# Norms and the last stage of a graph network, run as pipelines over pieces of seven blocks

### Which function is being tuned?

```python
h = jnp.maximum(_layernorm(x, axis=-1), 0.0)          # first norm
# attention, for l in (0, 1), on the rows h:
#   agg = segment_sum(alpha * gate * base_msg, dst)
#   h = relu(agg + h @ W0_w[l] + W0_b[l])
x = x + h                                             # skip row
h = jnp.maximum(_layernorm(x, axis=-1), 0.0)          # second norm
neigh_mean = segment_sum(h[src], dst) / maximum(deg, 1.0)[:, None]
out = x + relu((h + neigh_mean) @ W + b)              # last stage
```

### What was edited?

The function of the norm is written anew. It works on 14 pieces of seven blocks, and each piece has its own load of rows. Mean and variance come from the raw statistics by a few small VectorE instructions, done for four pieces at a time. The shift, the scale and the ReLU of the norm become one ScalarE activation for each block. In the second norm the second layer's combine is taken in: VectorE scales, GpSimd adds the own rows, VectorE applies the ReLU and adds the skip rows in one instruction, and each piece is stored as it is done. The skip rows stay on chip in `C.skip` to the end, so the table `skip_tab` is gone. The last stage also works in pieces: VectorE scales, GpSimd adds the `h` rows, TensorE transposes groups of four and three blocks straight from `acc`, adds the bias by a matmul with a row of ones, and VectorE finishes a group with one instruction; the output is stored in pieces. In the diff the removed bodies, which stand above, and blank lines are left out.

```diff
@@ -428,95 +428,166 @@
             dve.tensor_scalar(ag[:, 1, :], goes, -NEG, NEG, ALU.mult, ALU.add).then_inc(last_ready, 1)
...
+def norm_rows(nc, C, tag, x, last):
     with ExitStack() as st:
         K = Kit(nc, st, tag)
+        per = 7
+        rounds = BLOCKS // per
+        spans = [(r, min(r + 4, rounds)) for r in range(0, rounds, 4)]
         stats = K.sb("stats", [P, BLOCKS, 6])
...
+        total = K.sb("total", [P, BLOCKS])
+        apart = K.sb("apart", [P, BLOCKS])
+        spread = K.sb("spread", [P, BLOCKS])
         dev = K.sb("dev", [P, BLOCKS])
         rstd = K.sb("rstd", [P, BLOCKS])
...
+        shift = K.sb("shift", [P, BLOCKS])
+        inv = K.sb("inv", [P, BLOCKS])
+        own = K.sb("own", [P, 4, per if last else 1, D])
+        skip = C.skip if last else K.sb("rows", [P, BLOCKS, D])
+        rows_in = [K.sem(f"rows_in{r}") for r in range(rounds)]
+        own_in = [K.sem(f"own_in{i}") for i in range(4)]
+        cleared = K.sem("cleared")
+        inverted = K.sem("inverted")
+        scaled = K.sem("scaled")
         added = K.sem("added")
+        joined = K.sem("joined")
         counted = K.sem("counted")
...
+        link = K.sem("link")
         shifted = K.sem("shifted")
         rooted = K.sem("rooted")
...
+        ready = K.sem("ready")
         clipped = K.sem("clipped")
         stored = K.sem("stored")
         acc = C.acc
         block = K.block()
+        own_v = C.own_tab.rearrange("(r i p) d -> r p i d", p=P, i=per)
+        h_v = C.h_tab.rearrange("(r i p) d -> r p i d", p=P, i=per)
+        def chunk(r):
+            return slice(r * per, (r + 1) * per)
         @block.gpsimd
         def _(pool):
...
+            pool.memset(skip[:, FULL_BLOCKS, :], 0.0).then_inc(cleared, 1)
+            if not last:
+                pool.memset(acc[:, FULL_BLOCKS:BLOCKS + 1, :], 0.0).then_inc(cleared, 1)
+                return
+            for r in range(rounds):
+                pool.wait_ge(scaled, r + 1)
+                pool.wait_ge(own_in[r % 4], 16 * (r // 4 + 1))
+                a = acc[:, chunk(r), 0:D]
+                pool.tensor_tensor(a, a, own[:, r % 4, :, :], ALU.add).then_inc(added, 1)
         @block.sync
         def _(sp):
...
+            def load(r):
+                blocks = min(per, FULL_BLOCKS - r * per)
+                at = r * per * P
+                if last:
+                    if r >= 4:
+                        sp.wait_ge(added, r - 3)
+                    sp.dma_start(own[:, r % 4, :, :], own_v[r]).then_inc(own_in[r % 4], 16)
+                if r == rounds - 1:
+                    sp.wait_ge(cleared, 1 if last else 2)
+                    sp.dma_start(skip[0:TAIL_NODES, FULL_BLOCKS, :], x[FULL_BLOCKS * P:NODES, :]
+                                 ).then_inc(rows_in[r], 16)
+                sp.dma_start(skip[:, r * per:r * per + blocks, :],
+                             x[at:at + blocks * P, :].rearrange("(i p) d -> p i d", p=P)).then_inc(rows_in[r], 16)
+            def store(r):
+                sp.wait_ge(clipped, r + 1)
+                sp.dma_start(h_v[r], acc[:, chunk(r), 0:D]).then_inc(stored, 16)
+            for r in range(rounds):
+                load(r)
+                if last and r >= 9:
+                    store(r - 9)
+            if last:
+                for r in range(rounds - 9, rounds):
+                    store(r)
+                sp.wait_ge(stored, 16 * rounds)
         @block.vector
         def _(dve):
...
+            links = [0]
+            def linked():
+                links[0] += 1
+                dve.wait_ge(link, links[0])
+            def scale(r):
+                a = acc[:, chunk(r), 0:D]
+                dve.tensor_tensor(a, a, inv[:, chunk(r)].unsqueeze(2).to_broadcast([P, per, D]), ALU.mult
+                                  ).then_inc(scaled, 1)
+            def measure(r):
+                dve.wait_ge(rows_in[r], 32 if r == rounds - 1 else 16)
+                if last:
                     dve.wait_ge(added, r + 1)
...
+                    s = skip[:, chunk(r), :]
+                    dve.scalar_tensor_tensor(out=s, in0=acc[:, chunk(r), 0:D], scalar=0.0, in1=s, op0=ALU.max,
+                                             op1=ALU.add).then_inc(joined, 1)
+                    dve.wait_ge(joined, r + 1)
+                for b in range(r * per, (r + 1) * per):
+                    dve.bn_stats(stats[:, b, :], skip[:, b, :]).then_inc(counted, 1)
+            def variance(n):
+                r0, r1 = spans[n]
+                bs = slice(r0 * per, r1 * per)
+                dve.wait_ge(counted, r1 * per)
+                dve.tensor_tensor(total[:, bs], stats[:, bs, 1], stats[:, bs, 4], ALU.add)
+                dve.scalar_tensor_tensor(out=spread[:, bs], in0=stats[:, bs, 2], scalar=float(D) * EPS,
+                                         in1=stats[:, bs, 5], op0=ALU.add, op1=ALU.add)
+                dve.tensor_tensor(apart[:, bs], stats[:, bs, 1], stats[:, bs, 4], ALU.subtract).then_inc(link, 1)
+                linked()
+                dve.scalar_tensor_tensor(out=apart[:, bs], in0=apart[:, bs], scalar=0.25, in1=apart[:, bs],
+                                         op0=ALU.mult, op1=ALU.mult).then_inc(link, 1)
+                linked()
+                dve.scalar_tensor_tensor(out=dev[:, bs], in0=spread[:, bs], scalar=1.0 / D, in1=apart[:, bs],
+                                         op0=ALU.mult, op1=ALU.add).then_inc(shifted, 1)
+            def factors(n):
+                r0, r1 = spans[n]
+                bs = slice(r0 * per, r1 * per)
+                dve.wait_ge(rooted, n + 1)
+                dve.reciprocal(rstd[:, bs], dev[:, bs]).then_inc(link, 1)
+                linked()
+                dve.scalar_tensor_tensor(out=shift[:, bs], in0=total[:, bs], scalar=-0.5, in1=rstd[:, bs],
+                                         op0=ALU.mult, op1=ALU.mult).then_inc(ready, 1)
+            if last:
+                dve.tensor_scalar(inv[:, :], acc[:, 0:BLOCKS, D], 1e-16, None, ALU.add).then_inc(inverted, 1)
+                dve.wait_ge(inverted, 1)
+                dve.reciprocal(inv[:, :], inv[:, :]).then_inc(inverted, 1)
+                dve.wait_ge(inverted, 2)
+                scale(0)
+                scale(1)
+            for n, (r0, r1) in enumerate(spans):
+                for r in range(r0, r1):
+                    measure(r)
+                    if last and r + 2 < rounds:
+                        scale(r + 2)
+                    if n and r == r0:
+                        factors(n - 1)
+                variance(n)
+            factors(len(spans) - 1)
         @block.scalar
         def _(act):
...
+            for n, (r0, r1) in enumerate(spans):
+                bs = slice(r0 * per, r1 * per)
+                act.wait_ge(shifted, n + 1)
+                act.activation(dev[:, bs], dev[:, bs], ACT.Sqrt).then_inc(rooted, 1)
+                act.wait_ge(ready, n + 1)
+                for r in range(r0, r1):
+                    for b in range(r * per, (r + 1) * per):
+                        row_out = act.activation(acc[:, b, 0:D], skip[:, b, :], ACT.Relu, scale=rstd[:, b:b + 1],
+                                                 bias=shift[:, b:b + 1])
+                    row_out.then_inc(clipped, 1)
 def split3(dve, scratch, src, hi, mid, lo, done):
@@ -1356,103 +1427,130 @@
 def finish(nc, C, w1, b1, out):
     with ExitStack() as st:
         K = Kit(nc, st, "f_")
+        per = 7
+        rounds = BLOCKS // per
+        groups = [(r, r * per + n, min(4, per - n)) for r in range(rounds) for n in range(0, per, 4)]
         w = K.sb("w", [P, D])
...
+        bias = K.sb("bias", [1, 4, D])
         inv = K.sb("inv", [P, BLOCKS])
...
+        h = K.sb("h", [P, 4, per, D])
+        xt = K.sb("xt", [P, 2, 4, P])
+        xt_ps = [K.ps(f"xt_ps{i}", [P, 4, P]) for i in range(2)]
+        out_ps = [K.ps(f"out_ps{i}", [P, 4, D]) for i in range(2)]
         loaded = K.sem("loaded")
...
+        h_in = [K.sem(f"h_in{i}") for i in range(4)]
         inverted = K.sem("inverted")
         scaled = K.sem("scaled")
...
+        mixed = K.sem("mixed")
         turned = K.sem("turned")
         copied = K.sem("copied")
         projected = K.sem("projected")
...
         finished = K.sem("finished")
         stored = K.sem("stored")
...
+        acc, skip = C.acc, C.skip
+        h_v = C.h_tab.rearrange("(r i p) d -> r p i d", p=P, i=per)
         block = K.block()
+        def chunk(r):
+            return slice(r * per, (r + 1) * per)
         @block.sync
         def _(sp):
+            def load(r):
+                if r >= 4:
+                    sp.wait_ge(mixed, r - 3)
+                sp.dma_start(h[:, r % 4, :, :], h_v[r]).then_inc(h_in[r % 4], 16)
+            def store(r):
+                blocks = min(per, FULL_BLOCKS - r * per)
+                at = r * per * P
+                sp.wait_ge(finished, 2 * r + 2)
+                sp.dma_start(out[at:at + blocks * P, :].rearrange("(i p) d -> p i d", p=P),
```

(152 more changed lines are left out.)

### What did one profiled run look like?

The page is one execution under the profiler, slowest core; times in us unless marked ns, Lnnn a source line. Parts: engine busy times, 40 slices in busy tenths (PEclk is TensorE's granted clock), DMA queues, the critical chain, the costliest instruction groups (busy, mean ns, idle before and its releaser), DMA issues. The chain is left out here.

```text
span 7604.8 us, 193645 instructions
## 1 busy us (share of the span) xinstructions
PE 5816.0 (76%) x46725; PEld 4891.0 (64%) x46725; DVE 4953.3 (65%) x19172; ACT 3888.9 (51%) x16071; POOL 4756.8 (63%) x5032
## 2 busy tenths in 40 slices
PE   1589999999999958999999999991455555555554
PEld 0278888888888827888888888881333333333332
DVE  3877878777877777787878787776333333333334
ACT  0368888888888835888888888883000000000002
POOL 0077676666676606777667677660677777777771
PEclk9999999999999979999999999995555555555556
DMA  5354444444444435444444444443211111111113
GB/s 127 97 156 150 146 146 149 149 147 145 149 149 148 131 114 155 150 147 146 149 149 148 145 150 149 148 146 102 78 53 53 53 53 53 53 53 53 53 53 110
DMA packets 650004, 895.06 MB, mean 118 GB/s; under 512 B 319407, under 2 KB 448343, under 8 KB 649943
## 3 DMA queue, kind: packets, MB, share of 16 engines
q0 software_dynamic: 214032, 548.99, 24.2%
q1 hardware_dynamic: 435911, 345.37, 15.4%
HBM read 824.77 MB, written 68.91 MB: 118 GB/s over the span
## 5 line engine op out<-in xcount | busy, mean ns | idle before, releaser
L930 POOL DMA_INDIRECT a_got<-source_tab,a_index x3328 | 3159.3, 949 | 1333.6 <-issue 947.6
L968 PE MATMUL a_z_ps<-rel_tabs,a_hot 128*128 128x256 bf16 x16640 | 2372.6, 273 | 58.5 <-DVE a_hot L1082 41.0
L1327 PE MATMUL s_sum_ps<-s_got,s_sel 128*128 128x129 f32 x3328 | 1148.8, 478 | 1117.6 <-DVE s_sel L1343 911.9
L1309 POOL DMA_INDIRECT s_got<-h_tab,s_index x1664 | 1579.2, 949 | 509.1 <-issue 495.6
L1327 PEld LDWEIGHTS s_sum_ps<-s_got,s_sel 128*128 128x128 f32 x3328 | 800.3, 318 | 1466.2 <-DVE acc L1353 705.5
L968 PEld LDWEIGHTS a_z_ps<-rel_tabs,a_hot 128*128 128x128 bf16 x16640 | 1457.4, 98 | 244.3 <-issue 70.1
L1353 DVE TENSOR_TENSOR acc<-acc,s_sum_ps 128x129 f32 x1664 | 482.3, 290 | 1324.4 <-PE s_sum_ps L1327 1205.4
L1102 DVE SCALAR_TENSOR_TENSOR acc<-acc,a_shrink,a_sum_ps 128x129 f32 x3328 | 1148.2, 345 | 182.8 <-PE a_sum_ps L951 22.5
L1110 DVE SCALAR_TENSOR_TENSOR a_unread<-a_z_ps,a_bend 128x128 bf16<-128x128 f32 x3328 | 813.4, 284 | 578.8 <-PE a_z_ps L977 574.6
L1057 ACT ACTIVATE a_unread<-a_z_ps 128x128 bf16<-128x128 f32 x3328 | 871.1, 267 | 581.5 <-PE a_z_ps L977 551.7
L1419 ACT ACTIVATE f_x_now<-acc 128x128 f32<-128x128 f32 x1 | 0.3, 309 | 2178.1 <-DVE acc L1444 2178.1
(11 more groups left out here) (195 smaller groups left out, 4244.3 us busy)
## 6 DMA issues: line engine op xcount, KB each, us to landing
a_row_sb<-row_tab SPq DMA_DIRECT2D x418, 512.0 KB
a_got<-source_tab,a_index POOLq DMA_INDIRECT x3328
s_got<-h_tab,s_index POOLq DMA_INDIRECT x1664, 2.5
source_tab<-n_out SPq DMA_DIRECT2D x196, 128.0 KB, 1.7
own_tab<-n_out SPq DMA_DIRECT2D x196, 64.0 KB, 1.5
m_own<-own_tab SPq DMA_DIRECT2D x28, 448.0 KB, 3.6
a_gate<-gate_tab SPq DMA_DIRECT2D x416, 8.0 KB
skip_tab<-l_other SPq DMA_DIRECT2D x1, 6272.0 KB, 23.6
```

Of the source, the lines that this page charges most:

```text
L930: pool.indirect_dma_start(got[:, g, j, :, :].rearrange("p f d -> p (f d)"), None, C.source_tab, bass.IndirectOffsetOnAxis(ap=index[:, par, ...
L968: pe.matmul(z_ps[g % 2][:, j, :], hot[:, g // 2, pack, g % 2 * GROUP + j, :], C.rel_tabs[:, n, :, :].rearrange("p f d -> p (f d)"), start= ...
L1309: pool.indirect_dma_start(got[:, g, j, 0:D], None, C.h_tab, bass.IndirectOffsetOnAxis(ap=index[:, par, n:n + 1], axis=0)).then_inc(got_in[ ...
L1327: mm = pe.matmul(sum_ps[j // 2][:, j % 2, 0:AW], sel[:, g % 2, j, :], got[:, g, j, :], start=True, stop=True)
```

### How long did it take before?

| | |
|---|---|
| time, median of 3 runs | 7613.03 us (7611.99 to 7614.89) |
| time of the profiled execution | 7606.68 us |
| its span in the trace | 7604.8 us |
| busy: PE, DVE, ACT, POOL | 5816.0, 4953.3, 3888.9, 4756.8 us |
| first norm | about 147 to 237 us of the span |
| second combine and second norm | about 5180 to 5355 us |
| neighbour sums | about 5355 to 7444 us |
| last stage | about 7444 to 7605 us |

### What did the forecast say?

The prediction took three stages, each alone on the core with phases waiting for one another, to set the end, so overlap comes off in full: minus 36, 83 and 76 us sum to minus 195, giving 7415 us, range 7380 to 7465.

### Faster or slower?

The kernel now needs 5.9% more time.

The changed kernel takes 8063.95 us (median of 4 runs, 8053.2 to 8066.73) against 7613.72 us of the kernel before: a ratio of 1.059, 95% interval 1.0573 to 1.0607. It is slower by 450 us. The profiled execution has a span of 8064.6 us, 459.8 more than before.

What follows compares the result with a forecast made beforehand.

Steps and rivals of the forecast that it cites:

- The change acts in three stages, each alone on the core: First norm, combine with second norm, last stage: phases wait for one another, so overlap comes off in full, minus 195 us.
- The way to the other side: GpSimd's adds block VectorE's two-input passes, 14 us a piece, 392 us for 28; kernel about 7640 us; chance of slower 0.03.
- the 2 us of the prediction's estimate: GpSimd's two-input adds: about 2 us a piece, from the Trainium skill's about 2.6 cycles an element.
- the round of 4 us: Second norm: GpSimd's adds stay hidden as long as one takes under the round's 4 us.
- First norm, minus 36: First norm: loads run under statistics, then 98 ScalarE activations take 38 us; about 55 us instead of about 90.
- Combine and second norm, minus 83: Combine with second norm: VectorE keeps 54 us and chains of some 7, transfers need about 74; about 90 instead of 175.
- Last stage, minus 76: Last stage: stores, loads, adds run under TensorE near full clock; 68 us plus 15 fill and tail, 83 to 87 for 161.

### Why was the prediction wrong?

The kernel was expected to end at 7415 us, between 7380 and 7465, and took 8063.95. The main cause is the place of VectorE's edge loops in its code, one loop for each attention layer. An engine's code is read from memory in transfers of 8 KB, by the traces pieces of 128 instructions. The new norm left both loops 27 instructions earlier, where the 298 instructions of each touch four pieces instead of three. Five transfers then came with every pass, and VectorE waited for instructions to be read again: 5.3 us in a pass of the first layer, 3.3 in one of the second. With 40 idle instructions put ahead of the loops the changed kernel took 7440.72 us, 0.977 of the kernel before; with 128, a whole piece, which leaves the loops as they stood to the pieces, 8055.89. With 95 put ahead of them in the kernel before, that one took 8113.52.

- **"The change acts in three stages, each alone on the core".** This step failed. It put every other stage at nothing, without a reason, and added up the edited ones alone. The edge stages of the two attention layers, whose source is the same line for line, took 618 us more. That what the edited stages saved would come off in full held: they gave back 163 us, and with the loops put back into three pieces the whole kernel came out 176 us faster than the one before.
- **The way to the other side was looked for in the wrong place.** The rival was that GpSimd's adds block VectorE's passes with two inputs and take 14 us a piece. VectorE did wait for them (a small subtract took 1.95 us instead of 0.20), but the adds took 2.3 us each in the second norm and 1.9 in the last stage, about the 2 us of the prediction's estimate and under the round of 4 us that was to hide them. A slowdown by code placement was not among the rivals, and nothing in the rows of before could price it: that kernel's loops happened to stand well.
- **First norm, minus 36.** Right: it went from 91 to 53 us, by 38. The 98 activations kept ScalarE busy for 38.1 us, as forecast.
- **Combine and second norm, minus 83.** Right: 172 to 89 us. VectorE was busy 64.5 us, against 54 and 7 expected.
- **Last stage, minus 76.** That the rest would run under TensorE was right; that its clock would stay near full speed was not: 155 to 112 us, minus 43. TensorE was to need 68 us, since the loop before had a clock of 0.97. It was busy for 94.5 us of a window of 95.1 at a mean clock of 0.63. TensorE's groups of the changed kernel's last stage (count, busy us, mean ns, idle before):

```profile
L1522 PE MATMUL f_out_ps<-f_w,f_xt 128*128 128x128 f32 x196 | 43.3, 384 | 0.0
...
L1517 PE MATMUL f_out_ps<-f_bias,ones 1*128 1x512 f32 x28 | 24.2, 959 | 0.0
L1507 PE MATMUL f_xt_ps<-ident,acc 128*128 128x128 f32 x98 | 22.9, 375 | 12.2 <-POOL acc L1497 12.2
L1517 PE MATMUL f_out_ps<-f_bias,ones 1*128 1x384 f32 x28 | 18.9, 767 | 0.0
```

The bias matmuls alone are 43 us of TensorE's time, as much as the product itself. The clock made the difference in size. It stood at 0.50, the lower of its two levels, in each stretch of 10 us from 7960 to 8030, with TensorE busy all the time, and at 1.00 in the stretches from 8040 on. The changed kernel with 40 idle instructions more took 97 us for the same stage, at a mean clock of 0.73 from its first instruction to its last (the execution profiled is the fastest of its four). It had both levels there too; windows of it at the one and at the other, with PE busy (count) first and the clock third from the end:

```profile
7342.00:7357.00 15.00, 15.00 (x85) 9.92 (x85) 7.22 (x11) 3.41 (x7) 5.79 (x3) 1.00 0.51 157
7360.00:7394.00 34.00, 34.00 (x100) 21.03 (x99) 8.62 (x12) 4.35 (x8) 7.76 (x5) 0.50 0.36 108
```

At 2.4 GHz it did 85 of the stage's 350 matmuls in 15 us, which makes 62 us for all; at 1.2 GHz 100 in 34, which makes 119. What of this stage's work keeps the clock low while TensorE is busy throughout was not tried, so that cause stays open.

The forecast for the edited stages was therefore near: with the loops put back into three pieces, 7440.72 us lies inside the range given, 26 above the predicted value. Among the edited stages the last one is the term that was mis-sized: minus 43 us, or 58 with the 40 idle instructions, for minus 76.

On the mechanism, the Trainium skill, Runtime: NRT & Kernel Launch, section Instruction fetch mechanics, says that a taken branch whose target is outside the code held on chip has to fetch it first. The trace agrees: 3.07 us of idle VectorE right behind the branch, with an instruction transfer that began some 1 us into that wait. As what is held it gives two lines of 256 instructions, 32 KB. On the lines the runs differ: the transfers are 8 KB, and both layers were slow in the changed kernel and again with 128 instructions more ahead of them, where by lines of 256 one of the two loops would have touched only two lines each time. The 32 KB agree with what is seen, if three pieces of the loop and one fetched ahead stay, and four and one do not; that account of what is kept is argued from the counts and was not measured by itself.

### What carries over to other kernels?

A change of code in one stage moves the code of all later stages of that engine, and a loop (a body of code with a branch back) that is too long for its place pays on every pass: look at the time of the stages that were not edited first, and at instruction transfers (here 530 against 37) inside steady loops. Where an untouched loop shows "issue" waits right behind its branch, pad or trim the code ahead of it before judging the change; here 40 idle instructions turned 1.059 into 0.977. By the same count a loop of up to 257 instructions would touch at most three pieces of 128 from any place; that estimate was not run.

### What did the runs show of the hardware that was not expected?

- A VectorE loop of 298 instructions ran at 2294 us a layer or at 2526 to 2679, by where it began in the code, with no change of its work; five instruction transfers of 8 KB came with each pass of the slow ones.
- How far the loop's first instruction stood ahead of the boundary set how bad it was: with 4 instructions ahead there were two waits a pass (3.07 and 2.24 us) and a layer of 2677 to 2679 us, with 10 to 32 ahead one wait (3.31 us in the pass shown) and a layer of 2526 to 2554.
- VectorE instructions with two inputs from on-chip memory waited for a GpSimd add in progress. In the second norm of the changed kernel (timeline, start us and length us):

```profile
5788.16 1.97 POOL L482 TENSOR_TENSOR acc<-acc,l_own 128x896 f32<-128x896 f32 x1 [1.03 <-DVE acc L524]
5788.24 1.95 DVE L545 TENSOR_TENSOR l_apart<-l_stats 128x28 f32<-128x28 f32 x1
5790.23 0.19 DVE L547 SCALAR_TENSOR_TENSOR l_apart<-l_apart 128x28 f32<-128x28 f32 x1
```

The subtract of 28 columns took 1.95 us and ended with the add, as all three of its kind did in that norm (mean 1.95 us), where the same line took 0.20 us in the first norm, without adds beside it. The Trainium skill, GPSIMD Engine Reference, section 1, Specifications, says that GpSimd's ways into on-chip memory are shared with VectorE and contend with VectorE instructions of two such inputs; the trace agrees, with 1.95 us for 0.20.
